# Attention rows transposed in output order, and the third application as two 64-column matmuls per head

### Which function is being tuned?

```python
def step(carry, seg):                       # four segments of 64 tokens per batch row
    mem, z = carry
    qq, kk, vv = seg
    sigma_q = elu(qq) + 1.0
    scores = where(causal_mask, qq @ kk.T / scale, -inf)
    att_dot = softmax(scores) @ vv
    att_mem = sigma_q @ mem / (sigma_q @ z)
    sigma_k = elu(kk) + 1.0
    delta = vv - sigma_k @ mem / (sigma_k @ z)
    mem_new = mem + sigma_k.T @ delta
    z_new = z + sigma_k.sum(tokens)
    att = beta * att_mem + (1.0 - beta) * att_dot
    out = att.reshape(Bsz, SEG, H * DV) @ Wo
    # (att is (batch, head, token, DV): the reshape mixes heads and tokens)
    return (mem_new, z_new), out
...
xn = layernorm(x)
s = attention(xn)
g = silu(down(silu(gate(xn)) * up(xn)))
return x + s * g
```

### Which lines change?

The transposes of `att` write the bank `tr` in the order (r, b, s, a), in which the output wants the columns: element r of a run of sixteen now lies 32 elements after the one before. The evictions then read the bank straight through and write groups of four adjacent elements; before, they wrote one element every 128. The third application of a head was two accumulating matmuls of 128 stationary columns each, half of which (blocks 5 and 10 of `sig`) are zeros; now it is two matmuls of 64 stationary columns, each into its own half of the partitions, with no accumulation between them.

```diff
 def runs(t, tb, h):
-    return t.rearrange("p r (u g h a) -> p u h g a r", u=2, h=HU, a=NA)[:, tb % 2, h]
+    return t.rearrange("p r (u g h a) -> p u h r g a", u=2, h=HU, a=NA)[:, tb % 2, h]

 def in_runs(t):
-    return t[:, :].rearrange("p (g a r) -> p g a r", a=NA, r=RUN)
+    return t[:, :].rearrange("p (r g a) -> p r g a", a=NA, r=RUN)
...
 for a in range(2):
-    done = mm(cb[h][:, 0:V1], sig[:, par, h, (4 + 6 * a) * SEG:(6 + 6 * a) * SEG],
-              mem[:, h, 1 - a, :], start=a == 0, stop=a == 1)
+    block = 4 + 7 * a
+    done = mm(cb[h][a * SEG:(a + 1) * SEG, 0:V1], sig[:, par, h, block * SEG:(block + 1) * SEG],
+              mem[:, h, 1 - a, :], start=True, stop=True)
...
 for k in range(TPB):
-    done = nc.tensor.transpose(tr[h][:, :].rearrange("p (b s j) -> p s b j", b=BPB, j=SEG)[:, k],
+    done = nc.tensor.transpose(tr[h][:, :].rearrange("p (r b s a) -> p s b a r", b=BPB, s=TPB, a=NA)[:, k],
                                att[:, h, k, :], ident[:, :])
```

### What did one profiled run look like?

The page is one execution under the profiler, slowest core; times in us unless marked ns, Lnnn a source line. Parts: engine busy times, 40 slices in busy tenths (PEclk is TensorE's granted clock), DMA queues, the critical chain, the costliest instruction groups (busy, mean ns, idle before and its releaser), DMA issues.

```text
span 912.6 us, 19506 instructions
## 1 busy us (share of the span) xinstructions
PE 868.1 (95%) x6130; PEld 792.4 (87%) x6130; DVE 655.2 (72%) x1667; ACT 542.4 (59%) x1283; POOL 659.1 (72%) x591
## 2 busy tenths in 40 slices
PE   5989999999999999999999999999999999889997
PEld 3878989898989888898889888989898888889997
DVE  7788686878678877887687868787788777743323
ACT  4767565667566666666565656575666666633332
POOL 4699869878786878787977698677868799513223
PEclk9999999999999999999999999999999999999999
DMA  7400000000100010001000100001000000000112
GB/s 232 134 1 1 8 30 32 1 6 0 59 1 0 6 59 1 0 6 59 1 0 6 43 17 0 6 0 59 1 0 6 24 1 1 13 25 18 40 46 58
DMA packets 20762, 22.93 MB, mean 25 GB/s; under 512 B 1632, under 2 KB 18400, under 8 KB 20704
## 3 DMA queue, kind: packets, MB, share of 16 engines
q1 hardware_dynamic: 20704, 22.33, 7.7%
HBM read 15.76 MB, written 2.11 MB: 20 GB/s over the span
## 4 chain that ended last, share of the span: by engine, by line
PE 72%; DVE 18%; issue 5%; ACT 3%; DMA 1%; DVEq 1%; SPq 0%
PE pj L990 8%; PE pj L992 8%; PE pj L991 8%; PE cb L1154 6%; PE cb L1166 6%; PE sx L991 4%; PE sx L992 4%; PE sx L990 4%; PE sx L1037 4%; PE tr L1212 3%; PE sx L1194 3%; DVE mem L839 2%; DVE att L876 2%; DVE sig L790 2%; PE tr L1194 2%
## 5 line engine op out<-in xcount | busy, mean ns | idle before, releaser
L374 POOL TENSOR_SCALAR hit<-idx_now,small 128x544 f32<-128x544 int32 x128 | 273.8, 2139 | 9.5
L380 POOL TENSOR_TENSOR w_acc<-w_acc,hit 128x272 f32<-128x272 f32 x256 | 204.9, 821 | 13.2
L605 ACT ACTIVATE att_mem<-cb,small 64x128 f32<-64x128 f32 x256 | 92.9, 363 | 57.4 <-DVE small L847 51.1
L990 PE MATMUL pj<-xT_hi,w_hi 128*128 128x512 f32 x256 | 113.0, 442 | 3.1 <-DVE xT_lo L758 2.4
L854 DVE SCALAR_TENSOR_TENSOR delta<-cb,small,vb 64x128 f32<-64x128 f32 x256 | 89.7, 350 | 18.2 <-ACT att_mem L605 5.1
L992 PE MATMUL pj<-xT_hi,w_lo 128*128 128x512 f32 x256 | 102.3, 400 | 0.0
L991 PE MATMUL pj<-xT_lo,w_hi 128*128 128x512 f32 x256 | 101.8, 397 | 0.0
L540 ACT ACTIVATE prob<-sx,small 128x128 f32<-128x128 f32 x256 | 75.4, 409 | 43.6 <-DVE small L803 43.6
L889 DVE TENSOR_TENSOR attT_lo<-tr,attT_hi 128x512 fp32r<-128x512 f32 x64 | 73.0, 1142 | 36.8 <-ACT attT_hi L473 36.8
L473 ACT ACTIVATE v<-pj 128x512 f32<-128x512 f32 x64 | 37.7, 589 | 93.0 <-PE pj L992 93.0
L466 POOL TENSOR_TENSOR hT_lo<-h_f,hT_hi 128x512 fp32r<-128x512 f32 x24 | 32.4, 1354 | 80.4 <-ACT hT_hi L473 80.4
(11 more groups left out here) (145 smaller groups left out, 2543.8 us busy)
## 6 DMA issues: line engine op xcount, KB each, us to landing
idx_now<-looked SPq DMA_DIRECT2D x8, 272.0 KB, 2.4
looked<-w_acc SPq DMA_DIRECT2D x8, 272.0 KB, 2.4
xn<-in_L_attn_x SPq DMA_DIRECT2D x4, 512.0 KB, 8.4
w_raw<-in_L_attn_Wk SPq DMA_DIRECT2D x8, 256.0 KB, 2.8
w_raw<-in_L_attn_Wq SPq DMA_DIRECT2D x8, 256.0 KB, 3.2
w_raw<-in_L_attn_Wv SPq DMA_DIRECT2D x8, 256.0 KB, 3.5
xn<-in_L_attn_Wo SPq DMA_DIRECT2D x1, 2048.0 KB, 8.3
x_in<-in_L_attn_x SPq DMA_DIRECT2D x16, 128.0 KB, 2.7
```

The lines of the kernel that those rows point to most:

```text
L374: nc.gpsimd.tensor_scalar(hit[:, k % 2, :], idx_now[:, :], float(k), lut_bc[:, k:k + 1], ALU.is_equal, ALU.mult).then_inc(hit_done, 1)
L380: done = nc.gpsimd.tensor_tensor(w_acc[:, cols], w_acc[:, cols], hit[:, k % 2, cols], ALU.add)
L605: nc.scalar.activation(att_mem[rows, h, seg - 1, :], cb[h][rows, b * V1:b * V1 + DK], ACT.Copy, scale=r_den[rows, h, b:b + 1])\
L990: mm(out_, a_hi, b_hi, start=first, stop=False)
```

### How fast was the old version?

| | before |
|---|---|
| time, median of 3 runs | 914.6 us (914.14 to 914.71) |
| the profiled execution's own time | 914.38 us |
| its span | 912.6 us |
| PE busy | 868.1 us (95%) |
| PEld busy | 792.4 us (87%) |
| DVE busy | 655.2 us (72%) |
| ACT busy | 542.4 us (59%) |
| POOL busy | 659.1 us (72%) |
| granted TensorE clock, mean | 0.998 |
| chain that ended last | PE 72%, DVE 18%, issue 5%, ACT 3% |

### What was predicted before the run?

The prediction took TensorE, busy for 95% of the span, to set the pace. Its sum was 914.6 - 5 - 1 - 2, about 906.5 us, 8 times in 10 between 898 and 914.

### Did it help?

The kernel now needs 1.2% less time.

With both parts of the change the kernel took 903.35 us (median of 4 runs, 903.30 to 904.03) beside 914.65 us before on the same chip: a ratio of 0.9879, 95% interval 0.9862 to 0.9896. It is 11.3 us faster. The profiled execution took 903.38 us, its span is 901.6 us, and the granted clock is 0.996 (0.998 before).

What follows compares the result with a forecast made beforehand.

Steps and rivals of the forecast that it cites:

- the evictions would fall to about 600 and 700 ns: ScalarE's attT_hi falls from 1113 ns to about 600, VectorE's attT_lo from 1142 to about 700, without one-element writes.
- most of this is off TensorE's path: Some 33 us less work on ScalarE and 28 on VectorE, nearly all of it off the TensorE's path.
- half of its 10.7 us of waiting for the additions to `mem`: TensorE's wait for the additions to mem: half of 10.7 us, taken as 5 us, comes back.
- The other term of the order, 1 us at the end of the attention: The last transposes at the end of the attention: TensorE gets back about 1 us.
- the order would give 6 us in all: New order of transposed rows and evictions: 6 us gained, 5 from waits for mem and about 1 at the attention's end.
- one chance in three that the two halves run side by side: Third application: if the array's halves overlap, up to 0.4 us a step goes, 6 to 7 us over 16 steps.
- The weighed term of 2 us: Third application: 6 to 7 us at one chance in three, entered as 2 us in the sum.
- the other half of the steps would lose the application's gain again: In about half of the 32 steps TensorE waits after the third application, so its 0.4 us is lost there.
- The way to the other side: Transposes writing PSUM in steps of 32 elements: at half pace, 28 us more, about 936 us; slower given 0.12.

### Why was the prediction right, and where a size in it was off?

The kernel became 11.3 us faster (914.65 to 903.35 us, ratio 0.9879, interval 0.9862 to 0.9896), and the main cause is the evictions of the transposed rows, above all VectorE's. With the new order alone the kernel took 905.33 us beside 914.11 (ratio 0.9919, interval 0.9897 to 0.9941); with VectorE's remainder alone in the new order it took 907.65 beside 915.25 (ratio 0.9904, interval 0.9877 to 0.9932), with ScalarE's copy alone 910.25 (ratio 0.9950, interval 0.9931 to 0.9969). The rest is the third application: alone it gave 911.85 beside 914.11 (ratio 0.9976, interval 0.9960 to 0.9992).

- That the evictions would fall to about 600 and 700 ns was right: 619 and 685. So was that most of this is off TensorE's path: 57 us of busy time left the two engines, and the order alone moved the time by 8.8 us.
- That TensorE would get back half of its 10.7 us of waiting for the additions to `mem`, because part of these additions follow `attT_lo` in VectorE's order, was right: 4.8 us are left. In the steps with `Wo` VectorE goes from `sig_k` through `attT_lo` to the addition without a gap; in one of them `attT_lo` shrank by 0.42 us and the application starts 0.40 us earlier behind the first update. The waits that are left are longer ones, mostly in the first step of a pair of heads. The other term of the order, 1 us at the end of the attention, measured 1.3: the wait for the last eviction went from 2.6 to 1.3 us.
- That the order would give 6 us in all was somewhat low: 7.4 us by the ratio and 8.8 by the medians, though the interval, 5.4 to 9.4 us, holds 6 as well. Left out were the wait of the `sig_k` transposes for `attT_lo`, 1.5 us and now 0.7, and gains in the first step of each pair of heads, which ScalarE's shorter copy brings: with it alone in the new order these steps took 21.73 us beside 22.23. By which instructions it reaches TensorE there was not separated.
- The third application is where a size was off. The prediction gave one chance in three that the two halves run side by side, and put 0.4 us a step on it if they do, 6 to 7 us in all. They do run side by side: eight records took 0.59 us from start to next start, and with both matmuls of a head written to the same half of the partitions 1.03 us, the kernel then 908.79 us beside 914.11. But the application alone gave only 2.3 us. Its wide records had taken 0.81 us up to the next start, so the overlap gave 0.22, not 0.4, and the first narrow matmul starts 0.10 us later than a wide one did. That is about 0.15 us net a step. The weighed term of 2 us came close by luck: a chance that was too low stood beside a size that was too high.
- That the other half of the steps would lose the application's gain again held for the most part: there TensorE waits for VectorE's `att`. That wait grew from 6.0 to 7.5 us with the whole change and was 5.6 with the order alone. With both narrow matmuls in one half, and so a longer application, it was 0.6 us, and only the steps with `Wo` became longer, by 0.38 us each.
- The way to the other side, transposes slowed by writing PSUM in steps of 32 elements, did not come about: four of them took 0.44 us as before with adjacent writes. With the transposes as before and only the evictions reordered the kernel took 903.06 us, so the steps in PSUM cost nothing here.

One cost stood in no term: TensorE waits longer for GpSimd. Ahead of the first updates of two steps near the end of the attention it stands 2.2 us where it stood 0.9 before, and each time it goes on 0.10 us after GpSimd has finished `v_first`, which the update reads. With the order alone it is 2.2 us too. So 1.3 us of the gain were given back to an engine that the change leaves alone.

### What carries over to other kernels?

Go through an eviction in the order that makes its SBUF side adjacent, even if only in groups of four fp32 elements, and let PSUM take the steps: a loop order alone took 40 to 44% off two instructions. What that is worth is not their busy time but what stands directly behind them in the engine's order; here 57 us of busy time saved were worth 7 to 9 us. Then look for the engine that comes next: here GpSimd took back over 1 us. Two products of 64 output rows each should go to different halves of the partitions. But the first of a short burst started 0.10 us later here, so count the start-to-start distances on both sides of the burst before multiplying.

### What did the runs show of the hardware that was not expected?

- A ScalarE copy of 128x512 from PSUM took 1113 ns writing one fp32 element every 128, 620 ns writing groups of four adjacent ones, and 589 to 605 ns for wholly adjacent writes (up to 636 ns in the kernel before). VectorE's subtraction went from 1142 to 685 ns. The Trainium skill, page "SBUF — State Buffer", section "Door 1: The DMA port swizzle", says that SBUF has lines of 16 bytes and that each access that crosses to another line costs; four fp32 elements are such a line, and the traces agree.
- The reads of PSUM by both engines in steps of 16 elements took the same 620 and 686 ns as adjacent reads (619 and 685), and TensorE's fp32 transposes wrote PSUM in steps of 32 elements at the same 0.44 us for four. The same page says that any non-adjacent pattern in PSUM slows matmuls significantly; for fp32 transposes the measurement here differs, and it decides.
- Eight fp32 records of 64 stationary columns took 0.59 us in alternating halves of the partitions, 1.03 us in one half, and the same work 0.81 us with 128 stationary columns. So here a narrow matmul was not neutral where it couldn't overlap: it was slower than a wide one.
- The first narrow matmul behind wide ones started 0.54 us after the start of the four records ahead of it, where a wide one had started after 0.44; with both narrow matmuls in one half it was 0.53 us. The Trainium skill, page "TensorEngine Tiling (Array Packing)", section "Key Properties", says that a change of the tiling mode drains the TensorE and that tiles work independently of each other; the 0.10 us and the overlap agree with both.
